# Mamba layer: a new prologue and round order, and the state sums of the second half of each round on VectorE

### What does this kernel compute?

```python
h = einsum('bhid,oi,od->bho', x, weighted_sum, weight)      # token mixer
h = h + mamba(layernorm(h))
h = h + experts(layernorm(h))                               # 4 shared slices, 16 experts, top 4
...
# mamba: 512 channels, 16 states, scan over the tokens
x_in, z = split(x @ W_in); u = silu(conv4(x_in) + conv_b)
dt_lr, Bm, Cm = split(u @ W_xproj)
delta = softplus(dt_lr @ W_dt + b_dt)
h_t[d, n] = exp(delta_t[d] * A[d, n]) * h_{t-1}[d, n] + (delta_t * u_t)[d] * Bm_t[n]
y_t[d] = sum_n h_t[d, n] * Cm_t[n]
out = ((y + D_skip * u) * silu(z)) @ W_out
```

### Which lines change?

VectorE sums all sixteen states of the second 256 channels, the first of them as a copy into the banks; TensorE sums all of the first 256. The first batch's preparation has an order and PSUM banks of its own, and the norm of batch 1 follows the first scan. In round 0 the side work comes four steps later. In later rounds the four step-size products use three banks, the tokens' second half and the norm come one step later, the experts begin at step 15 instead of 14 (three steps take two experts instead of two), and the first projection of the next batch but one stands before the output projection. Five products on zeros run on TensorE before the first load has landed.

```diff
-ON_VECTOR = (14, 15) + tuple(range(26, KSTEP))
+ON_VECTOR = tuple(range(NS, KSTEP))
...
+                        first=["x0", "x1", "x2", "x3", "z0", "z1", "xd", "dt0", "dt1", "dt2", "dt3", "z2", "z3"])
...
+                        first=["tap0", "tap1", "thu0", "tap2", "thu1", "tap3", "thu2", "thz0", "thu3", "thz1", "xd",
+                               "abs0", "abs1", "abs2", "abs3", "exp0", "exp1", "thz2", "thz3", "ln0", "ln1"])
...
+    FIRST_SHIFT = 4
+
+    def x_bank(n, c):
+        return (4, 6, 7, 4)[c] if n else 4 + c
+
+    def z_bank(n, c):
+        return (6, 7, 6, 7)[c] if n else 2 + c % 2
+
+    def dt_bank(n, c):
+        return (4, 6, 4, 4)[c] if n else (5, 6, 7, 4)[c]
+
+    def tok_bank(n):
+        return 0 if n == 1 else 6
+
+    moe_at = [15 + j - (j >= 4) - (j >= 7) - (j >= 13) for j in range(MOE)] + [KSTEP, KSTEP + 1]
...
-                if hi and b:
-                    sp.wait_ge(norm_tensor.sem, norm_tensor.at(b, "tok_lo"))
+                if hi and b == 1:
+                    sp.wait_ge(norm_tensor.sem, norm_tensor.at(0, "tok"))
+                elif hi and b or b == 1 or b == 2:
+                    sp.wait_ge(norm_tensor.sem, norm_tensor.at(b - 1 + hi, "tok_lo"))
                 elif b:
                     sp.wait_ge(norm_tensor.sem, norm_tensor.at(b - 1, "tok"))
-                dst = x_first_hi if hi and b == 0 else x_in[:]
+                dst = x_first_hi if hi and b < 2 else x_in[:]
...
+                    late = 0 if r else FIRST_SHIFT
+                    if k == 12 + late and r + 2 < B:
                         load_x(r + 2, 1)
-                    if k == 16 and r + 3 < B:
+                    if k == 17 + late and r + 3 < B:
                         load_x(r + 3, 0)
...
+                elif k == 0:
+                    pool.wait_ge(norm_tensor.sem, norm_tensor.at(1, "tok"))
...
@@ scalar: first round
...
+                if n == 0:
+                    first_tap(0)
+                    first_tap(1)
+                    u_gate(0)
+                    first_tap(2)
+                    u_gate(1)
+                    first_tap(3)
+                    u_gate(2)
+                    z_gate(0)
+                    u_gate(3)
+                    z_gate(1)
+                    columns()
+                    for c in range(DC):
+                        magnitude(c)
+                    softplus_exp()
+                    z_gate(2)
+                    z_gate(3)
+                    softplus_ln()
+                    return
...
@@ tensor
...
-                    if n:
+                    if n >= 2:
                         pe.wait_ge(prep_vector.sem, prep_vector.at(n - 1, "zg3"))
+                        pe.wait_ge(prep_scalar.sem, prep_scalar.at(n - 1, "abs1"))
...
+                if n == 0:
+                    pe.wait_ge(norm_vector.sem, norm_vector.at(0, "xn"))
+                    for c in range(DC):
+                        project_in(x_bank(0, c), c)
+                    norm(1, 9)
+                    project_in(z_bank(0, 0), DC)
+                    project_in(z_bank(0, 1), DC + 1)
+                    columns()
+                    after_scalar("xd")
+                    for c in range(DC):
+                        step(c, dt_bank(0, c))
+                    after_vector("zg0")
+                    project_in(z_bank(0, 2), DC + 2)
+                    after_vector("zg1")
+                    project_in(z_bank(0, 3), DC + 3)
+                    norm(1, 12)
+                    norm(1, 13)
+                    return
...
-                    step(0)
+                    step(0, dt_bank(n, 0))
                 if k == 8:
+                    after_vector("zg2")
+                    step(1, dt_bank(n, 1))
                     after_scalar("abs0")
-                    step(1)
-                    after_scalar("abs1")
-                    step(2)
+                    step(2, dt_bank(n, 2))
                 if k == 9:
                     after_scalar("abs2")
-                    step(3)
-                if k == 11:
+                    step(3, dt_bank(n, 3))
+                if k == 10:
                     after_scalar("abs3")
-                    step(0)
-                    after_vector("delta0")
-                    step(1)
-                if k == 12:
-                    after_vector("delta1")
-                    step(2)
-                    after_vector("delta2")
-                    step(3)
+                    step(0, 4)
+                if 11 <= k <= 13:
+                    after_vector(f"delta{k - 11}")
+                    step(k - 10, 4)
...
-                if k == NS:
-                    pe.wait_ge(end_vector.sem, end_vector.at(r, "gated0"))
+                elif k == 0:
+                    pe.wait_ge(norm_scalar.sem, norm_scalar.at(1, "h"))
...
+            pe.wait_ge(setup_vector.sem, setup_vector.at(0, "warm"))
+            for w in range(5):
+                mm(ps[:, w % 2, :], xc[:, 0, 0:P], xc[:, 1, :], True, True)
             pe.wait_ge(tok_loaded, TOK_LOADS)
             pe.wait_ge(setup_vector.sem, setup_vector.at(0, f"tok{XC - 1}"))
-            for k in range(PREP_END):
+            for k in range(NORM_END):
                 norm(0, k)
             pe.wait_ge(loaded, LOADS)
             pe.wait_ge(setup_vector.sem, setup_vector.at(0, "pad"))
-            for k in range(PREP_END):
-                prep(0, k)
-                norm(1, k)
+            prep(0, 0)
             for r in range(B):
                 if r == 1:
-                    pe.wait_ge(experts_loaded, EXPERT_LOADS)
                     pe.wait_ge(down_loaded, 16)
+                late = 0 if r else FIRST_SHIFT
                 for k in range(KSTEP + 1):
-                    if r + 1 < B:
-                        prep(r + 1, k)
+                    if r == 0 and k < 3:
+                        norm(1, 14 + k)
+                    if r + 1 < B and (k or r == 0):
+                        prep(r + 1, k - late)
                     if r + 2 < B:
-                        norm(r + 2, k)
+                        norm(r + 2, k - late)
                     if r:
                         route(r - 1, k)
                         for j in range(MOE + 1):
@@ -713,8 +794,12 @@
                                 expert_step(r - 1, j)
                     if k and k - 1 not in ON_VECTOR:
                         sum_states(r, k - 1)
+                if r + 2 < B:
+                    prep(r + 2, 0)
                 if r:
                     expert_step(r - 1, MOE + 1)
+                else:
+                    pe.wait_ge(experts_loaded, EXPERT_LOADS)
                 project(r)
...
@@ vector
...
-                if k == 11:
-                    step_size(0)
-                    step_size(1)
-                if k == 12:
-                    step_size(2)
-                    step_size(3)
+                if 11 <= k <= 14:
+                    step_size(k - 11)
...
+                if k == NS:
+                    dve.wait_ge(end_vector.sem, end_vector.at(r, "gated0"))
+                    V.tensor_copy(ps[:, 0:2, :], h[:, k % TILES]).then_inc(sum_vector.sem, 1)
+                    return
                 wait_summed(dve, r, k - 1)
                 V.tensor_tensor(ps[:, 0:2, :], ps[:, 0:2, :], h[:, k % TILES], ALU.add).then_inc(sum_vector.sem, 1)
...
-            for k in range(PREP_END):
-                norm(0, k)
-            dve.wait_ge(loaded, LOADS)
+            dve.wait_ge(small_loaded, SMALL_LOADS)
             V.tensor_scalar(taps[:], taps[:], 0.5, None, ALU.mult).then_inc(setup_vector.sem, 1)
             V.tensor_scalar(tap_b[:], tap_b[:], 0.5, None, ALU.mult).then_inc(setup_vector.sem, 1)
 
@@ -935,9 +1030,9 @@
             V.tensor_copy(pick_expert[:], picks_f[:]).then_inc(setup_vector.sem, 1)
             V.memset(comb_p[:], 0.0).then_inc(setup_vector.sem, 1)
             dve.wait_ge(setup_vector.sem, setup_vector.at(0, "pad"))
-            for k in range(PREP_END):
-                prep(0, k)
-                norm(1, k)
+            for k in range(NORM_END):
+                norm(0, k)
+            prep(0, 0)
             input_scale(0, 0)
             for r in range(B):
                 for k in range(KSTEP):
```

More of the change, by code:

```diff
@@ L35, with __init__ @@
 class Steps:
-    def __init__(self, sem, names):
+    def __init__(self, sem, names, first=None):
         self.sem = sem
         self.names = list(names)
+        self.first = list(first or names)
         self.index = {n: k + 1 for k, n in enumerate(self.names)}
-        assert len(self.index) == len(self.names)
+        self.first_index = {n: k + 1 for k, n in enumerate(self.first)}
+        assert len(self.index) == len(self.names) and len(self.first_index) == len(self.first)
     def at(self, rnd, name):
-        return rnd * len(self.names) + self.index[name]
+        if self.first == self.names:
+            return rnd * len(self.names) + self.index[name]
+        if rnd == 0:
+            return self.first_index[name]
```

(70 more changed lines are left out.)

72 lines of the change are left out of this document (34 added, 38 removed).

### What does the profiler show before the change?

The page is one execution under the profiler, slowest core; times in us unless marked ns, Lnnn a source line. Parts: engine busy times, 40 slices in busy tenths (PEclk is TensorE's granted clock), DMA queues, the critical chain, the costliest instruction groups (busy, mean ns, idle before and its releaser), DMA issues. The chain is left out here.

```text
span 2615.8 us, 17465 instructions
## 1 busy us (share of the span) xinstructions
PE 2300.1 (88%) x5384; PEld 987.8 (38%) x5412; DVE 1651.6 (63%) x1991; ACT 779.9 (30%) x1161; POOL 1243.2 (48%) x544
## 2 busy tenths in 40 slices
PE   6895599898998998989888986979999998888998
PEld 2332234333333433433333432433444443343443
DVE  2276767867777786686687778653449999732000
ACT  1343333343253333343334332311330000301211
POOL 0189867767766775875776889710000000500000
PEclk8797789989988989998997998989999999989999
DMA  4133232232222223322222333201000000675321
GB/s 172 62 118 118 93 103 89 83 95 89 96 77 96 90 81 102 88 90 98 86 84 81 91 96 103 84 4 37 4 0 0 0 0 0 241 267 209 115 81 56
DMA packets 104149, 227.50 MB, mean 87 GB/s; under 512 B 14258, under 2 KB 25322, under 8 KB 97156
## 3 DMA queue, kind: packets, MB, share of 16 engines
q1 hardware_dynamic: 99220, 200.30, 23.9%
q10 hardware_dynamic: 2304, 16.78, 1.6%
q0 software_dynamic: 2544, 9.44, 0.9%
HBM read 201.83 MB, written 24.64 MB: 87 GB/s over the span
## 5 line engine op out<-in xcount | busy, mean ns | idle before, releaser
L332 POOL TENSOR_TENSOR h<-h,c_row 128x1024 f32<-128x1024 f32 x256 | 608.4, 2376 | 294.3 <-DVE h L805 280.2
L326 POOL TENSOR_TENSOR h<-du,b_row 128x1024 f32<-128x1024 f32 x256 | 603.1, 2356 | 188.7 <-DVE du L798 92.0
L805 DVE TENSOR_TENSOR_SCAN h<-ps,h 128x512 f32<-128x512 f32 x512 | 609.1, 1211 | 81.3 <-POOL h L326 49.1
L358 ACT ACTIVATE ps<-delta,a_neg 128x512 f32<-128x512 f32 x512 | 349.0, 689 | 471.6 <-DVE h L805 471.3
L495 PE MATMUL ps<-h,ident 128*128 128x512 f32 x768 | 419.4, 678 | 59.7 <-POOL h L332 35.8
L495 PE MATMUL ps<-m_act,down_w 128*128 128x512 f32 x512 | 248.0, 608 | 15.2 <-DVE m_act L837 15.1
L495 PEld LDWEIGHTS ps<-h,ident 128*128 128x128 f32 x768 | 156.5, 211 | 268.8 <-issue 192.2
L495 PE MATMUL ps<-mx,up_w 128*128 128x512 f32 x512 | 242.8, 596 | 11.6 <-DVE m_act L830 11.6
L1524 POOL MEMSET base_f<- 128x128 f32 x1 | 0.2, 204 | 518.9 <-POOLq L1061 518.9
L830 DVE SCALAR_TENSOR_TENSOR m_act<-m_act,ps 128x512 f32<-128x512 f32 x160 | 108.9, 680 | 196.8 <-ACT m_act L455 196.8
L455 ACT ACTIVATE m_act<-ps 128x512 f32<-128x512 f32 x160 | 95.5, 597 | 295.0 <-PE ps L495 295.0
(11 more groups left out here) (198 smaller groups left out, 2755.7 us busy)
## 6 DMA issues: line engine op xcount, KB each, us to landing
b_row<-bc_dram SPq DMA_DIRECT2D x256, 256.0 KB, 3.2
c_row<-bc_dram SPq DMA_DIRECT2D x256, 256.0 KB, 3.1
tw<-in_tw_dram SPq DMA_DIRECT2D x16, 1024.0 KB, 13.1
own_w<-mixed ACTq DMA_DIRECT2D x16, 1024.0 KB, 7.8
tw<-own_w SPq DMA_DIRECT2D x16, 1024.0 KB, 7.2
x_in<-in_x_dram SPq DMA_DIRECT2D x15, 1024.0 KB, 5.1
out_dram<-x_in POOLq DMA_DIRECT2D x8, 512.0 KB, 7.5
part_w<-base_part POOLq DMA_DIRECT2D x6, 512.0 KB, 6.6
```

The source lines that it names most:

```text
L326: nc.gpsimd.tensor_tensor(h[:, k % TILES], du[:, 2 * half:2 * half + 2, :], spread_over(b_row[:, k % 2, :], 2), ALU.mult)\
L332: nc.gpsimd.tensor_tensor(h[:, k % TILES], h[:, k % TILES], spread_over(c_row[:, k % 2, :], 2), ALU.mult)\
L358: A.activation(ps[:, 2 + i, :], delta[:, r % 2, c, :], ACT.Exp, scale=a_neg[:, c, n:n + 1]).then_inc(scan_scalar.sem, 1)
L805: V.tensor_tensor_scan(v, ps[:, 2 + i, :], v, 0.0, ALU.mult, ALU.add).then_inc(scan_vector.sem, 1)
```

### How long did it take before?

| | before |
|---|---|
| launches | 2604.53, 2610.65, 2618.46 us |
| profiled execution, its own time | 2617.82 us |
| span | 2615.8 us |
| granted TensorE clock, mean | 0.919 |
| busy over the span: PE, DVE, ACT, POOL | 2300.1, 1651.6, 779.9, 1243.2 us |
| busy from 430 to 1700 us (1270 us): PE, DVE, ACT, POOL | 1132.96, 935.95, 472.15, 939.35 us |
| scans (L805) | 512, first at 123.0 us, last at 1705.5 us |
| sums of states on DVE (L810) | 64 |

### What was expected?

PE was taken as busiest in the scan rounds, with DVE becoming the limit in their second half at nearly the same pace. 2611 - 35 (prologue) - 30 (round order), the split at zero, gave 2546 us, range 2500 to 2595.

### Did it help?

Run time went down by 6.5%.

The changed kernel takes 2440.62 us (median of four launches, 2431.8 to 2446.25), the kernel before 2607.59 us beside it (four launches): a ratio of 0.9355, 95% interval 0.9307 to 0.9403. That is 167 us less, where 65 us less were forecast and 2500 us was the low end of the range. The profiled execution took 2443.07 us, its span 2441.0 us at a mean granted TensorE clock of 0.938 (before 0.919).

A forecast was written before the change was run, and what follows sets the result against it.

The forecast's parts named there:

- prologue: Before the first scan: the norm now follows that scan, which starts near 87 and not at 123.02 us; 35 us less.
- round order: In six rounds: token load one step later and own banks for step-size products; 5 us each, 30 us less.
- the split: Second half of each round: state sums move from PE to DVE, eight a round net; counted as zero gain.
- The second half of a round: Steps of 5.9 us: DVE would need 5.0 us and become the limit at nearly PE's pace; zero gain.
- The middle of a round: GpSimd's 9.81 us wait behind a token load: later load and separate step-size banks save 5 us in six rounds, 30 us.
- The way to slower: DVE waits at paired experts without reserve, 10 us more in each of seven rounds, about 2625 us; slower 0.06.

### Why was the prediction wrong?

The measured gain is 167 us (2607.59 to 2440.62 us), the forecast was 65. It is no single cause: prologue and round order without the split take off 97 us (2509.80 us measured), and the split takes off 69 us more. The forecast fails at two steps: it put the split at nothing, and it had no term for the wait at the start of a round, which the runs put at 42 us. Hardly any of the second halves' gain can come from TensorE's clock, whose granted mean there was 0.98 before and 0.99 after (rounds 1 to 6).

**The prologue** was forecast at 35 us: the step sizes no longer wait behind the second batch's token products and norm. That step held. The first scan moved from 123.02 to 80.46 us, 42.5 us. The forecast counted 22 us from the first two z gates to the scan, and they took 23.2; but these gates themselves end 7.9 us sooner, at 57.2 and not at 65.1 us, which the estimate left out. (The last two z gates end at 72.6 us before and 72.4 us after.) Of the 7.9 us, 5.3 us are batch 0's own norm (its last multiplication starts at 35.37 and not at 40.67 us), and 3.1 of these are the token mixer's first eight products on TensorE (sixteen instructions), which took 10.17 us before and 7.10 us behind the five products on zeros. No run undoes the prologue or the zero products alone. Round 0 took 3.1 us more (165.2 for 162.1), which is not clear of scatter: the kernel with extra down products, the same as this one in round 0, took 170.0.

**The second half of a round** was forecast at zero: VectorE was said to need 5.0 us a step, nearly TensorE's pace. This step failed: TensorE was what limited these steps, and VectorE's need was priced too high. The forecast added up the durations of five instructions. In the timeline VectorE's instructions begin before the ones ahead of them have ended (a sum of 1.23 us takes 1.14 us of the engine), and the step is 4.56 us, under GpSimd's 4.63, which now sets the pace: its next product follows with no wait. TensorE's step with a sum was 5.36 us with no idle time in it. The Trainium skill, "Perfetto Trace Analysis", section "Optimizing Scalar/DVE Operations", says that part of a profiled VectorE duration overlaps the next instruction, and "Vector Engine (DVE) Microarchitecture Reference", section 5.2, gives 1.0417 ns a column and about 75 ns an instruction for integer streams, which is an estimate of 1.14 us for 1024 columns and of 0.61 us for 512. This trace agrees for the sum (1.14 us) and nearly for a gate of 512 columns (0.58 us); a scan of 512 columns takes 1.13 us from start to start.

The single steps therefore went from 5.4 to 4.6 us, and the steps with two experts from 9.0 to 7.0 and 6.8 us. Measured in the old order the split took off 53 us, in the new one 69. That TensorE's load is the cause, and not the waits for sums, is shown by one execution in which VectorE kept all its sums and TensorE made 84 pairs of down products twice, 1.72 us more each time, in the same steps: 5.4 us a step again, 97 us more in all, and VectorE's wait before the gate from 600 to 1400 us (92.0 us before the change, 16.2 after) back at 75.9. The forecast also missed that the new order by itself makes the second half worse, 96.3 us for 92.0; most of it is the third step with two experts, 9.0 us where it took 5.8. In the nine steps (17 to 25 of a round) that it took for its sum, 53.4 us became 50.2; with the new order and the old split they took 58.5 (round 4 each time).

**The start of a round** was not in the forecast at all, and this omission is its largest miss in the order. The diff moves one projection of 1.7 us ahead of the 7 to 9 us output projection. Before, VectorE's convolution waited for it and held up the scan behind it, in each of six rounds (6.4 to 9.2 us, 8.17 in round 4). With that one move undone the changed kernel took 2482.61 us, 42 us more. GpSimd's wait there, 9.21 us in round 4, was its longest in that round but one; the forecast reckoned only with the longest, the 9.81 us before a row of B.

**The middle of a round** was forecast at 5 us a round, 30 in all, from the later x load and the new banks of the step-size products. The mechanism held: the load put back by one step costs 27 us (a wait of 13.62 us for the row of B), the step-size products put back, with their banks, waits and VectorE additions, cost 29 us. Each alone is worth what both were forecast to bring. The parts undone singly are 42, 27 and 29 us and the prologue about 40, more than the 97 us of prologue and order together; what the later experts cost (4.3 us in each second half) is part of the difference, and how the rest overlaps was not measured. Nor was the clock's share: in the first halves of rounds 1 to 6 the mean granted TensorE clock was 0.87 before and 0.92 after, and 0.89, 0.90 and 0.89 with the projection, the load and the step-size products put back.

**The way to slower**, VectorE without reserve at the double steps and 10 us more in each of seven rounds, did not come (added to the forecast it makes 2616 us, not the 2625 stated): these steps got shorter, and with the split alone in the old order the kernel was 53 us faster as well.

### What carries over to other kernels?

When work moves between engines, compare their paces by start-to-start times in a steady stretch, not by sums of durations; here the sum said 5.0 us and the engine did 4.56. Where each engine takes its work in the order of its program, look in every round for the longest waits of the engine that sets the pace and follow each back: a 1.7 us product queued behind a long one cost 42 us, at a place where no engine was short of capacity. A costly part of a change (a third double step) can be largely hidden by another, so parts are worth undoing one at a time.

### What did the runs show of the hardware that was not expected?

Scatter between launches went with the granted TensorE clock: with the split alone, one execution took 2528.97 us at 0.933 and four took 2550 to 2555 us at 0.923 to 0.924, the program being the same. From 430 to 1400 us the changed kernel was granted 0.95 and the kernel before 0.92, with TensorE busy 869.68 and 877.43 us of the 970: the shorter waits went with a higher clock, not with less TensorE work done in the stretch (2110 and 2077 instructions).

```profile
430.00:1400.00 970.00, 869.68 (x2110) 364.00 (x2111) 832.81 (x1051) 413.67 (x603) 777.28 (x334) 0.95 0.32 100
```

The line above is the windows view after (PE, weight loads, DVE, ACT and POOL busy with their counts, granted clock, DMA share, GB/s), the one below the kernel before.

```profile
430.00:1400.00 970.00, 877.43 (x2077) 373.28 (x2090) 710.28 (x899) 366.53 (x545) 694.22 (x298) 0.92 0.28 90
```

TensorE's first sixteen MATMUL instructions for the token mixer show a second thing. Before the change they started 0.85 us or more apart until 16.1 us and some 0.43 us apart from there on, 10.17 us in all. Behind the five products on zeros, whose own first five starts are 0.81 to 1.02 us apart, they were 0.43 us apart from the second on and took 7.10 us. The granted clock printed for 10 to 20 us is 1.00 in both kernels, so it does not show this difference.
